# Dot products in eighths between the one-hot lookups of the next tile, and TensorE's periods as a loop

## The diff under test

The 512 products of a tile are cut into eighths `d0` to `d7`, and moved from the end of their tile's period into the next one, between the single lookups `l0` to `l4` of the next tile. The tile's transposes `c0` to `c7` follow, in eight units of three or four fields, and layer 1 of the tower ends the period. As `turned` exists once, the first lookup's move now waits for the tile before to be through with its products. Periods 2 to 15 of TensorE become a loop over one tile: a wait whose count grows with the tile compares with a value worked out from the loop's number. The other engines stay unrolled, in a new order. Three buffers instead of two take the table pieces, and all are loaded ahead of the weights. Waits in `feature`, the layers and `dots` change in the form shown for the first ones.

```diff
-ROW_UNITS = 8
+UNITS = 8
+LOADED = 3
...
-def schedule(t):
-    order = "c0 c1 c2 c3 c4 c5 c6 h0 c7 d" if t == 0 else "c0 h0 c1 f c2 1 c3 h1 c4 2 c5 3 c6 d"
+def schedule(t, n_tiles):
+    if t == 0:
+        order = "c0 c1 c2 c3 c4 c5 l0 l1 l2 c6 c7"
+    elif t == 1:
+        order = "d0 l0 d1 d2 l1 d3 d4 l2 d5 d6 l3 d7 l4 c0 c1 f c2 c3 c4 c5 c6 c7 1"
+    elif t < n_tiles:
+        order = "d0 l0 d1 d2 l1 d3 d4 2 l2 d5 d6 l3 3 d7 l4 c0 c1 f c2 c3 c4 c5 c6 c7 1"
+    else:
+        order = "d0 d1 d2 2 d3 d4 d5 3 d6 d7"
     return [(x[0], int(x[1:] or 0)) for x in order.split()]
...
-    return [range(a, min(a + FG, n_fields)) for a in range(h, n_fields, FG)]
+    n = n_fields - h
+    sizes = [n // UNITS + (k < n % UNITS) for k in range(UNITS)]
+    return [range(h + sum(sizes[:k]), h + sum(sizes[:k + 1])) for k in range(UNITS)]
+def ring_uses(t, n_tiles, n_fields):
+    for kind, k in schedule(t, n_tiles):
+        if kind == "c":
+            yield "c", k
+        if kind == "l":
+            for u, slots in enumerate(units(t, "h", n_fields)):
+                if k == slots[-1]:
+                    yield "h", u
...
-        def split_after(t, kind, k):
-            if kind != "c":
-                return []
-            n = cold_no[t, k]
-            return [n] if n < LOADS else []
+        def split_after(t, k):
+            n = cold_no[t, k] + 1
+            return [n] if n < UNITS else range(n, LOADS) if n == UNITS else []
...
-                if j > 1:
-                    sp.wait_ge(parts_made_dve, 2 * (j - 1))
-                sp.dma_start(loaded[j % 2][:], table_of(j)).then_inc(table_landed[j % 2], 16)
+                if j >= LOADED:
+                    sp.wait_ge(parts_made_dve, 2 * (j + 1 - LOADED))
+                sp.dma_start(loaded[j % LOADED][:], table_of(j)).then_inc(table_landed[j % LOADED], 16)
...
+            def at(count, step, t, i):
+                return count if i is None else i * step + (count - t * step)
+            def ring_free(use, c, t, i):
                 if use >= RING:
-                    pe.wait_ge(ring_moved[c], use + 1 - RING)
-            def turn(t, k):
-                use, n = use_no[t, "c", k], cold_no[t, k]
-                pe.wait_ge(rows_landed[n % ROW_UNITS], landed_count(n))
+                    pe.wait_ge(ring_moved[c], at(use + 1 - RING, USES, t, i))
+            def turn(k, t, i):
+                use, slots = use_no[t, "c", k], units(t, "c", N)[k]
+                pe.wait_ge(rows_landed[k], at(landed_count(cold_no[t, k]), 16 * len(slots), t, i))
                 for c in range(DC):
-                    ring_free(use, c)
-                    for a in range(len(units(t, "c", N)[k])):
-                        last = pe.transpose(ring_ps[use % RING][:, c, a, :], rows[n % ROW_UNITS][:, a, c * P:(c + 1) * P], ident[:])
+                    ring_free(use, c, t, i)
+                    for a in range(len(slots)):
+                        last = pe.transpose(ring_ps[use % RING][:, c, a, :], rows[k][:, a, c * P:(c + 1) * P], ident[:])
                     last.then_inc(ring_ready, 1)
-            def look_up(t, k):
-                use = use_no[t, "h", k]
-                pe.wait_ge(one_hot_made, made_by(t, k))
+            def look_up(h, t, i):
+                u = h // HG
+                use, slots = use_no[t, "h", u], units(t, "h", N)[u]
+                if h == slots[0]:
+                    pe.wait_ge(one_hot_made, at(made_by(t, u), len(units(t, "h", N)), t, i))
                 if t < 2:
-                    pe.wait_ge(parts_made_dve, 4 * (units(t, "h", N)[k][-1] + 1))
+                    pe.wait_ge(parts_made_dve, 4 * h + 4)
                 for c in range(DC):
-                    ring_free(use, c)
-                    for a, h in enumerate(units(t, "h", N)[k]):
-                        for v in range(VC):
-                            for x in range(PARTS):
-                                last = pe.matmul(ring_ps[use % RING][:, c, a, :], parts[:, x, h, v, c * P:(c + 1) * P],
-                                                 one_hot[:, v, h, :], start=(v == 0 and x == 0),
-                                                 stop=(v == VC - 1 and x == PARTS - 1))
-                    last.then_inc(ring_ready, 1)
-            def dots(t):
-                for moved in ring_moved:
-                    pe.wait_ge(moved, uses_before(t + 1))
-                if t:
-                    pe.wait_ge(squared, 2 * t)
-                for g in range(SQ):
+                    if h == slots[0]:
+                        ring_free(use, c, t, i)
+                    for v in range(VC):
+                        for x in range(PARTS):
+                            last = pe.matmul(ring_ps[use % RING][:, c, h - slots[0], :], parts[:, x, h, v, c * P:(c + 1) * P],
+                                             one_hot[:, v, h, :], start=(v == 0 and x == 0),
+                                             stop=(v == VC - 1 and x == PARTS - 1))
+                    if h == slots[-1]:
+                        last.then_inc(ring_ready, 1)
+            def dots(k, t, i):
+                if k == 0:
+                    for moved in ring_moved:
+                        pe.wait_ge(moved, at(uses_before(t), USES, t, i))
+                    if t > 1:
+                        pe.wait_ge(squared, at(2 * (t - 1), 2, t, i))
+                for g in range(k * DG, (k + 1) * DG):
                     for c in range(DC):
                         for q in range(Q):
                             x = turned[:, c, g * Q + q, :]
                             last = pe.matmul(dots_ps[q * SQ:(q + 1) * SQ, g, :], x, x, start=(c == 0), stop=(c == DC - 1))
-                last.then_inc(dots_ready, 1)
-            def feature(n):
+                if (k + 1) * DG == SQ:
+                    last.then_inc(dots_ready, 1)
...
             pe.wait_ge(ident_ready, 1)
-            for t in range(TILES):
-                for kind, k in schedule(t):
+            def period(t, i=None):
+                for kind, k in schedule(t, TILES):
                     if kind == "c":
-                        turn(t, k)
-                    elif kind == "h":
-                        look_up(t, k)
+                        turn(k, t, i)
+                    elif kind == "l":
+                        look_up(k, t, i)
+                    elif kind == "d":
+                        dots(k, t, i)
                     elif kind == "f":
-                        feature(t - 1)
+                        feature(t, i)
                     elif kind == "1":
-                        layer1(t - 1)
+                        layer1(t, i)
                     elif kind == "2":
-                        layer2(t - 1)
-                    elif kind == "3":
-                        layer3(t - 1)
+                        layer2(t, i)
                     else:
-                        dots(t)
-                if t == 0:
-                    pe.wait_ge(ends_landed, 32)
-                    pe.transpose(hid2_ps[:, 0, 0:2 * C2], ends[:], ident[0:2 * C2, 0:2 * C2]).then_inc(ends_turned, 1)
+                        layer3(t, i)
+            period(0)
+            pe.wait_ge(ends_landed, 32)
+            pe.transpose(hid2_ps[:, 0, 0:2 * C2], ends[:], ident[0:2 * C2, 0:2 * C2]).then_inc(ends_turned, 1)
+            period(1)
+            with pe.Fori(2, TILES) as i:
+                period(2, i)
+            period(TILES)
             last_tower(TILES - 1)
...
         def move_turned(eng, copy, c, t, kind, k):
             use, slots = use_no[t, kind, k], units(t, kind, N)[k]
             eng.wait_ge(ring_ready, DC * use + (1 + c))
+            if t and kind == "h" and k == 0:
+                eng.wait_ge(dots_ready, t)
...
             make_one_hot(0, 0)
+            make_one_hot(1, 1)
+            split(0)
             for t in range(TILES):
-                if t == 1:
-                    make_one_hot(1, 1)
-                for kind, k in schedule(t):
-                    if kind in "ch":
-                        move_turned(dve, dve.tensor_copy, 0, t, kind, k)
-                        for j in split_after(t, kind, k):
+                for kind, k in ring_uses(t, TILES, N):
+                    if kind == "h" and k == 0:
+                        if t > 1:
+                            move_y(t - 2)
+                        if t + 1 < TILES:
+                            dve.wait_ge(ring_ready, DC * use_no[t, "h", k] + DC)
+                            make_one_hot(t + 1, k)
+                    move_turned(dve, dve.tensor_copy, 0, t, kind, k)
+                    if kind == "h" and k == 0 and t:
+                        square(t - 1)
+                    if kind == "c":
+                        for j in split_after(t, k):
                             split(j)
-                    if kind == "h" and t + 1 < TILES and not (t == 0 and k):
-                        dve.wait_ge(ring_ready, DC * use_no[t, "h", k] + DC)
-                        make_one_hot(t + 1, k)
```

(126 more changed lines are left out.)

## The program it belongs to

```python
e = jnp.stack([tbl_0[ids[:, 0]], ..., tbl_31[ids[:, 31]]], axis=1)      # [2048, 32, 256]
dots = jnp.einsum('bnd,bmd->bnm', e, e)
z = dots[:, iu, ju]                                                    # pairs i < j: [2048, 496]
h = jnp.concatenate([z, dense_ctx], axis=1)                            # [2048, 512]
h = jnp.maximum(h @ W_top1 + b_top1, 0.0)
h = jnp.maximum(h @ W_top2 + b_top2, 0.0)
y = h @ W_top3
```

## Baseline

| | |
|---|---|
| Time, median of 3 | 743.98 us (743.31 to 746.72) |
| The profiled execution's own time | 747.81 us, span 745.5 us |
| TensorE matmul (PE) busy | 577.8 us, 77% |
| GpSimd (POOL) busy | 424.3 us, 57% |
| VectorE (DVE) busy | 226.4 us, 30% |
| ScalarE (ACT) busy | 155.4 us, 21% |
| Mean granted clock of TensorE | 0.865 |
| Chain that ended last | PE 73%, issue 15%, DMA 6%, DVE 4% |

### Profiler output for the unedited kernel

How to read it: one execution, slowest core, us unless ns; L and a number is a source line. 1 busy time by engine, 2 the same in 40 slices (tenths; PEclk the granted TensorE clock), 3 DMA queues, 4 the chain that set the end, 5 groups by cost and what they waited for, 6 DMA issues and landing times.

```text
span 745.5 us, 28994 instructions
## 1 busy us (share of the span) xinstructions
PE 577.8 (77%) x13701; PEld 545.5 (73%) x13701; DVE 226.4 (30%) x497; ACT 155.4 (21%) x293; POOL 424.3 (57%) x441
## 2 busy tenths in 40 slices
PE   1326578896969779696978969696988969696976
PEld 1316577896959679695968869595978869596976
DVE  0544253151323214141322314132332414232211
ACT  1342122030212103021211203121121302121121
POOL 6777556375574737666573756557474755656000
PEclk9999589796989979797987979797897969898896
DMA  5586433133242423324241432424142432323000
GB/s 164 157 231 182 128 91 112 57 95 103 73 126 60 124 60 96 102 86 112 65 125 52 118 92 82 106 80 126 58 122 71 107 93 78 102 72 95 3 3 3
DMA packets 27297, 70.99 MB, mean 95 GB/s; under 512 B 9638, under 2 KB 9786, under 8 KB 27052
## 3 DMA queue, kind: packets, MB, share of 16 engines
q0 software_dynamic: 20832, 56.91, 28.3%
q1 hardware_dynamic: 6348, 12.24, 4.9%
HBM read 69.11 MB, written 0.01 MB: 93 GB/s over the span
## 4 chain that ended last, share of the span: by engine, by line
PE 73%; issue 15%; DMA 6%; DVE 4%; ACT 1%; SPq 0%; DVEq 0%
PE ring_ps L348 29%; PE dots_ps L363 17%; PE ring_ps L334 13%; PE feat_ps L383 8%; DMA loaded<-in_table 4%; PE hid_ps L394 4%; DMA hot_ids<-in_ids 2%; DVE turned L457 2%; PE hid_ps L401 1%; DVE one_hot L466 1%; PE feat_ps L374 1%; DVE loaded L472 1%; ACT parts L544 1%; DVE parts L474 1%; PE ring_ps L418 0%
## 5 line engine op out<-in xcount | busy, mean ns | idle before, releaser
L316 POOL DMA_INDIRECT rows<-in_table,rows_all x434 | 423.5, 976 | 260.9 <-PE ring_ps L334 136.2
L348 PE MATMUL ring_ps<-one_hot,parts 125*128 125x128 bf16 x3744 | 229.0, 226 | 9.8 <-DVE parts L474 9.8
L348 PEld LDWEIGHTS ring_ps<-one_hot,parts 125*128 125x128 bf16 x3744 | 227.1, 102 | 11.9 <-issue 10.8
L363 PE MATMUL dots_ps<-turned 128*32 128x32 f32 x8192 | 124.7, 223 | 115.2 <-issue 98.3
L363 PEld LDWEIGHTS dots_ps<-turned 128*32 128x32 f32 x8192 | 109.8, 133 | 131.8 <-issue 111.4
L334 PE MATMUL ring_ps<-ident,rows 128*128 128x128 f32 x868 | 134.7, 305 | 34.4 <-DMA rows<-in_table,rows_all 29.2
L457 ACT COPY turned<-ring_ps 128x512 f32<-128x512 f32 x144 | 94.4, 656 | 225.7 <-PE ring_ps L348 184.8
L334 PEld LDWEIGHTS ring_ps<-ident,rows 128*128 128x128 f32 x868 | 110.9, 158 | 40.6 <-DMA rows<-in_table,rows_all 22.6
L457 DVE COPY turned<-ring_ps 128x512 f32<-128x512 f32 x144 | 93.5, 658 | 151.2 <-PE ring_ps L348 97.9
L466 DVE TENSOR_SCALAR one_hot<-hot_ids,row_no 125x384 bf16<-125x384 int32 (+1 forms) x248 | 78.9, 390 | 91.2 <-PE ring_ps L348 77.1
L485 DVE STREAM_TRANSPOSE squares<-dots_ps 128x512 f32<-128x512 f32 x32 | 21.0, 695 | 228.5 <-PE dots_ps L363 228.5
(11 more groups left out here) (36 smaller groups left out, 76.2 us busy)
## 6 DMA issues: line engine op xcount, KB each, us to landing
rows<-in_table,rows_all POOLq DMA_INDIRECT x434
loaded<-in_table SPq DMA_DIRECT2D x10, 500.0 KB
hot_ids<-in_ids SPq DMA_DIRECT2D x16, 312.5 KB
w_sb<-in_W_top SPq DMA_DIRECT2D x1, 1024.0 KB, 9.4
w_sb<-in_W_top SPq DMA_DIRECT2D x1, 512.0 KB, 11.8
out<-y_row SPq DMA_DIRECT2D x16, 0.5 KB
ids_all<-in_ids SPq DMA_DIRECT2D x1, 240.0 KB, 2.6
dense_sb<-in_dense_ctx SPq DMA_DIRECT2D x1, 128.0 KB, 12.2
```

Of the source, the lines that this page charges most:

```text
L316: pool.indirect_dma_start(rows[n % ROW_UNITS][:, a, :], None, table, bass.IndirectOffsetOnAxis(ap=rows_all[:, t, f:f + 1], axis=0),).then_ ...
L348: last = pe.matmul(ring_ps[use % RING][:, c, a, :], parts[:, x, h, v, c * P:(c + 1) * P], one_hot[:, v, h, :], start=(v == 0 and x == 0), ...
L363: last = pe.matmul(dots_ps[q * SQ:(q + 1) * SQ, g, :], x, x, start=(c == 0), stop=(c == DC - 1))
```

## On the chip

The kernel now needs 2.6% less time.

The changed kernel takes 725.49 us (median of 4 runs, 724.57 to 728.9) against 745.35 us before in the same session: a ratio of 0.9737, 95% interval 0.9686 to 0.9789. The profiled execution has a span of 722.3 us, 23.2 us less than before.

A forecast was written before the change was run, and what follows sets the result against it. TensorE, limited by instruction delivery, sets the pace. Per tile 7.2 us removed, less 3.6, 1 and 1 added, nets 1.6 to 2: 25 us over 14 tiles, plus 4 and 7 early, giving 708 us, range 670 to 750.

The forecast's parts named there:

- mechanism for the gain: TensorE's dot products: lookups placed between every 64 or 128 products cover most of a packet's 3.7 us delivery.
- price for the loop: TensorE's loop over tiles: an estimated 3.6 us a tile for jumping back, and 1 us for waits on register values.
- The new order saves 7.2 us of gaps and slow clock a tile: TensorE, each tile: issue waits fall from 6.6 to 1.5 us, a 0.6 us move wait is hidden, slow clock returns 1.5.
- The jump costs one delivery, 3.6 us.: End of TensorE's loop body: jumping back over more than a packet adds an estimated 3.6 us a tile, from packet spacing.
- The forecast's own way to a slower kernel: TensorE's loop: register arithmetic isn't hidden and the jump costs two packets; period 45 us, kernel 765 us; chance of slower 0.20.
- Waits on register values, 1 us a tile.: TensorE's loop: some 40 waits on register values, priced by no profile row, were allowed 1 us a tile.
- 1 us a tile where transposes wait for VectorE.: Fourth bank of transposes on TensorE: waits about 1 us a tile while VectorE makes a one-hot.
- 4 us in the first period, 7 us at the start.: Beginning of the kernel: the unrolled first period gains 4 us; three table buffers with earlier splits gain about 7.
- GpSimd's floor of 34 us: GpSimd's 27 gathers a tile: 34 us with the spaces between them, a floor below the new period of 41 us.

## Afterwards

### Why the prediction was right, and which of its terms were wrong

The forecast of 708 us with a range of 670 to 750 held the 725.49 us, and its direction was right. Its mechanism for the gain was right too: products that stood in one block had outrun the delivery of their instructions, and lookups between them cover it. Its price for the loop was wrong, and that the total still came within 18 us is in part luck. Of the 36 us that it forecast, the two traces show 23.2: the 14 tiles gave 10.5 in place of 25 and the start lost 0.7 in place of gaining 7, but the first period gave 13.6 in place of 4.

**The main cause of the outcome is the jump back of TensorE's loop, which costs 6.4 us a tile and eats nearly all that the new order gives.** In the changed kernel layer 1 starts every 42.46 us. With TensorE's code shifted by 150 instructions (75 idle-time transposes ahead of its first unit), loop and order as they are, it starts every 36.08 us and the kernel takes 643.38 us, 0.8636 of before in place of 0.9737. Written out without a loop it takes 651.52 us, 0.8773. Before the change a tile took 42.57 us (596.0 us for 14).

- *The new order saves 7.2 us of gaps and slow clock a tile, less 2 us for register waits and VectorE.* Too small by 1.3: without the jump's cost the gain was net 6.5 us, 42.57 to 36.08.
- *The jump costs one delivery, 3.6 us.* This is the term that failed: it cost 6.4 us where it lay, and nothing that shows as idle time 150 instructions further on. The branch itself does take 3.6 us (median, against 0.2 in the shifted code), but some 2 us of it pass behind layer 1. The trace shows two gaps at each jump, about 2 us ahead of the first eighth and 2 us or more after 62 of its 64 records, because the target lies in the middle of a packet and the rest of that packet is used up before the next has come. Then the granted clock is low (0.69 over 11 us around one jump, a mean of stretches at 2.4 and 1.2 GHz, and 1.00 in a period without one), and 48 lookups take 4.3 to 5.3 us in place of 2.85. The forecast's own way to a slower kernel, a jump that costs two packets, had half of this; the kernel ended faster because the order's gain was larger too.
- *Waits on register values, 1 us a tile.* Nothing measurable: with a loop body of two tiles, a period took 36.3 us without a jump and 42.2 over one, with the same kind of waits in both; the loop with shifted code (36.08) is no slower than constants in the written-out one (36.64).
- *1 us a tile where transposes wait for VectorE.* It was 2.4 us: 1.3 ahead of the fifth unit while VectorE made a one-hot, as forecast but for the place (the fourth), and 1.1 ahead of the first two, which wasn't seen. VectorE copied y, which comes with layer 3, ahead of the next one-hot of 2.7 us, though the lookup that frees the one-hot had ended 5 us before. With the copy moved behind, loop kept, the kernel took 706.44 us, 0.9516 of before.
- *4 us in the first period, 7 us at the start.* The first period gave 13.6 us: TensorE was idle 7.8 us less in it and busy 5.8 us less, at a mean granted clock of 0.92 in place of 0.76. The start gave nothing: first products at 74.05 us, 73.36 before. Three table buffers and earlier splits were there, but the loads of row numbers, one-hot ids and `ends` had come to stand behind table pieces. With the row numbers and `ends` put back the first products started at 69.06 us and one run took 715.59 us.
- *GpSimd's floor of 34 us lies below the period.* Right: at 36.08 us a period it still held, by some 2 us. The late copy of y and the shifted code were not tried together; GpSimd leaves them no more than that to gain.

Why the shift helps by more than the second gap: instructions come to TensorE in packets of 16 KB, 256 instructions each. In the changed kernel nine packets came in every pass behind a jump; with the shift none came in the loop, and 20 in the whole run. The body is 1,724 products and weight loads and 22 instructions of the sequencer, 6.8 packets. By the position of its gaps it touches eight packets in the changed kernel and seven when it starts near a packet's start. Two controls bear this out: a shift by a whole packet changes nothing (722.35 us, 137 packets), and half a packet more of products inside the shifted loop brings 137 packets and the gaps back (707.87 us, against an estimated 657 for the added 1 us of products in each of 14 periods). That the bound lies between seven and eight packets touched is inferred from these placements; no other lengths were tried.

The Trainium skill, page "Runtime: NRT & Kernel Launch", section "Instruction fetch mechanics", says that a branch whose target isn't in a window of two 16 KiB pages forces a fetch. The changed kernel agrees with it, but the shifted loop does not: it jumps back over 6.8 packets of that size without a fetch. The same section gives TensorE's instruction memory as 128 KiB, eight times 16 KiB. The measured bound fits that if, as nine packets a pass for eight touched suggest, one packet beyond the body is fetched as well; here the measurement decides.

### What to carry to other kernels

Look at the queue of instructions before and after putting an engine's code into a loop: if its packets don't fall, as here (136 against 108), the loop's code is delivered anew on each pass, and the branch's own line in the trace shows it (3.6 us against 0.2). A body of about seven packets, as this one, can gain or lose more by where it starts in a packet than by its order of work: here 11% of the time, from 75 idle-time transposes ahead of the loop. When small instructions outrun their delivery, interleave them with longer ones; and when an engine's order is changed, go through what the helping engines wait for first, since here a copy placed one item too early cost 1.5 us a tile.

### What the runs showed of the hardware that was not expected

- TensorE ran 14 passes of a loop of 6.8 packets of instructions with no delivery of code (20 packets in the whole run), while it got nine packets a pass when the same loop lay 150 instructions off. The taken branch took 0.2 us in the one case and 3.3 to 4.0 us in the other.
- Straight code of TensorE showed its large gaps where small products ran faster than one packet in 3.7 us (a group of 128 products ran for 2.2 us and the next started 3.7 us after it did); written out, with lookups between the products, its "issue" waits ahead of the dots were 13.1 us in all, against 98.3 before.
- Waits whose values TensorE works out from the loop's number had no measurable cost in this kernel.
